# Two small copies a batch, asked for by SyncE instead of ScalarE

## The edit

Both calls of `send_shift`, with the function, leave ScalarE's program for SyncE's. In SyncE's order half 1 of batch i - 1 comes at step 1 ahead of the load of `x_res`, and half 0 of batch i at step 8, behind the 24 copies of step 5. The copies themselves and the semaphores they wait for and raise stay.

```diff
+            def send_shift(n, o):
+
+                sp.wait_ge(shift_saved, 2 * n + o + 1)
+                sp.dma_start(q_stack[n % 4][ROWS:P:32, 2 * o:2 * o + 2, :].bitcast(F32), shift_rows[o][:].bitcast(F32)
+                             ).then_inc(shift_in[o], 16)
...
                     if s == 0 and split_at(i + 1) is not None:
                         load_weights(split_at(i + 1))
+                    if s == 1 and live(i - 1):
+                        send_shift(i - 1, 1)
+                    if s == 8 and live(i):
+                        send_shift(i, 0)
                     if s == 1 and live(i - 3):
...
-            def send_shift(n, o):
-
-                act.wait_ge(shift_saved, 2 * n + o + 1)
-                act.dma_start(q_stack[n % 4][ROWS:P:32, 2 * o:2 * o + 2, :].bitcast(F32), shift_rows[o][:].bitcast(F32)
-                              ).then_inc(shift_in[o], 16)
...
-                    if s == 2 and live(i - 1):
-                        send_shift(i - 1, 1)
...
-                    if s == 8 and live(i):
-                        send_shift(i, 0)
```

## What the kernel has to compute

```python
q1, q2, k1, k2 = (heads(w, 8) for w in (q1_w, q2_w, k1_w, k2_w))   # 16 heads of 8
v = heads(v_w, 16)
att1 = softmax(where(causal, q1 @ k1.T / sqrt(8), -inf))
att2 = softmax(where(causal, q2 @ k2.T / sqrt(8), -inf))
y = (att1 - lam * att2) @ v                  # lam: one number a head
y = (y - mean(y)) / sqrt(var(y) + 1e-5) * (1 - LAMBDA_INIT)
x = layernorm(x + y.reshape(B, T, 256) @ c_w)
top_w, top_i = top_k(x @ gate_w + gate_b, 2)  # 8 experts, softmax over the two
out = sum_e combine[e] * (gelu(x @ w1[e] + b1[e]) @ w2[e] + b2[e])
x = layernorm(x + out + gelu(x @ ws1 + bs1) @ ws2 + bs2)
```

## The kernel as it stood

| what | before |
|---|---|
| median of 3 runs | 1497.32 us |
| profiled execution, its span | 1494.36 us, 1492.6 us |
| busy share: TensorE, VectorE, ScalarE, GpSimd | 85%, 72%, 64%, 61% |
| mean granted TensorE clock | 0.891 |
| the shift rows' copies | 64 of 16 KB, issued by ScalarE, 543 ns each (median) |
| the spreading copies | 768 of 64 KB, issued by SyncE, 672 ns each (median) |
| TensorE's score matmuls waiting for the shift rows' copies | 27.5 us in 10 waits |
| half 0 of the batch shown below: saved, issued | 506.25 us, 508.18 us |

### Its profile

One profiled execution on the slowest core, in us unless ns is written; L12 is line 12 of the kernel. 1 busy time (PEld: TensorE's weight loads), 2 busy tenths in 40 slices (PEclk: granted clock), 3 DMA queues, 4 the chain that ended last, 5 costly groups with the idle time before them and its releaser, 6 DMA issues. The chain is left out here.

```text
span 1492.6 us, 31773 instructions
## 1 busy us (share of the span) xinstructions
PE 1262.9 (85%) x10601; PEld 841.2 (56%) x10601; DVE 1071.2 (72%) x2409; ACT 953.1 (64%) x1484; POOL 908.7 (61%) x1448
## 2 busy tenths in 40 slices
PE   2478989989989989998899998983399999999974
PEld 2244555655555555555555555542277777777643
DVE  4256877787797797697698698641566666667897
ACT  1035776666676676576677666551288887878776
POOL 2014656558867867767777867766404555565576
PEclk9558989989999898899899899785699999999998
DMA  3546563645545663544645544001355666664453
GB/s 56 68 63 79 93 96 92 81 100 88 107 100 93 114 88 101 95 90 106 97 104 100 105 79 80 22 18 43 113 192 201 214 240 222 225 234 152 128 155 106
DMA packets 114154, 169.44 MB, mean 114 GB/s; under 512 B 16101, under 2 KB 64151, under 8 KB 108874
## 3 DMA queue, kind: packets, MB, share of 16 engines
q1 hardware_dynamic: 103626, 149.43, 44.7%
q0 software_dynamic: 9088, 16.94, 4.1%
q10 hardware_dynamic: 1280, 1.05, 0.4%
HBM read 78.83 MB, written 38.97 MB: 79 GB/s over the span
## 5 line engine op out<-in xcount | busy, mean ns | idle before, releaser
L778 DVE TENSOR_REDUCE maxima<-pair 128x2 f32<-128x512 f32 (+1 forms) x768 | 492.9, 683 | 166.2 <-PE pair L971 163.6
L635 ACT ACTIVATE probs<-pair 128x1024 f32<-128x1024 f32 x384 | 392.5, 1022 | 128.8 <-PE pair L960 124.4
L503 POOL TENSOR_SCALAR_AFFINE_SELECT probs<-probs 128x512 f32<-128x512 f32 (+1 forms) x384 | 301.5, 792 | 270.7 <-ACT probs L635 267.4
L952 PE MATMUL pair<-k_stack,q_stack 24*128 24x256 f32 (+1 forms) x2048 | 234.0, 326 | 82.6 <-DVE maxima L778 33.5
L952 PEld LDWEIGHTS pair<-k_stack,q_stack 24*128 24x128 f32 x2048 | 161.1, 201 | 196.0 <-DVE maxima L778 114.4
L1365 POOL DMA_INDIRECT y_dram<-y_row,xin x156 | 154.0, 987 | 153.2 <-DVE y_row L1511 114.0
L960 PE MATMUL pair<-q_stack,k_stack 25*128 25x128 f32 (+1 forms) x2048 | 234.7, 330 | 3.9 <-ACT probs L635 3.9
L1546 DVE TENSOR_TENSOR h_lo<-h,h_hi 128x512 fp32r<-128x512 f32 x220 | 164.8, 753 | 86.2 <-ACT h_hi L1428 86.0
L1010 PE MATMUL pair<-probs,v_aug 128*32 128x512 f32 (+1 forms) x2048 | 217.7, 548 | 0.0
L971 PE MATMUL pair<-causal,ident_bf 128*128 128x256 bf16 (+1 forms) x768 | 192.6, 336 | 0.0
L960 PEld LDWEIGHTS pair<-q_stack,k_stack 25*128 25x128 f32 x2048 | 160.5, 205 | 8.1 <-ACT probs L635 4.3
(11 more groups left out here) (204 smaller groups left out, 2457.7 us busy)
## 6 DMA issues: line engine op xcount, KB each, us to landing
w_block<-w_dram SPq DMA_DIRECT2D x39, 1024.0 KB, 5.0
q_stack<-part_hi SPq DMA_DIRECT2D x256, 64.0 KB
k_stack<-part_hi SPq DMA_DIRECT2D x256, 64.0 KB
xin<-xs_dram SPq DMA_DIRECT2D x39, 260.0 KB, 4.6
q_stack<-part_lo SPq DMA_DIRECT2D x128, 64.0 KB
k_stack<-part_lo SPq DMA_DIRECT2D x128, 64.0 KB
w_block<-y_dram SPq DMA_DIRECT2D x16, 512.0 KB, 4.2
w_dram<-fw_hi SPq DMA_DIRECT2D x9, 512.0 KB, 3.2
```

Source lines behind the costliest of these rows:

```text
L503: nc.gpsimd.affine_select(out=v, in_=v, compare_op=ALU.is_ge, fill=0.0, base=0, pattern=[[0, v.shape[1]], [1, P]], channel_multiplier=-1). ...
L635: nc.scalar.activation(probs[s // 6][:, s % 6].rearrange("p b q -> p (b q)"), exp_pair[:].rearrange("p b q -> p (b q)"), ACT.Exp, scale=SC ...
L778: nc.vector.reduce_max(dst, src, AX.X).then_inc(max_done, 1)
L952: mm(max_bank[(c + b) % 3][:, a * w:(a + 1) * w], q[r, g, at:at + P], k[r, g, m * T:m * T + w], start=(a == 0), stop=False, skip_group_che ...
```

## Forecast, written ahead of the run

Attention was taken to be bound by a loop through half 0's late arrival: 9.2 us more for each of 30 batches (276 us), plus 75 for clock, less most of 25 for half 1, giving 1825 us, range 1735 to 1905.

## Timing with the edit

The kernel now needs 25.7% more time.

The kernel takes 1880.6 us (median of 4 runs, 1874.43 to 1885.87) where the kernel before, timed beside it, takes 1495.46 us: a ratio of 1.2569, 95% interval 1.2515 to 1.2623. The loss of 385 us lies in the attention stage: ScalarE's exponentials start between 90.6 and 1002.6 us before and between 95.2 and 1395.0 us after, and what follows the last of them takes 489 us before and 488 us after.

A forecast was written before the change was run, and what follows sets the result against it.

The forecast's parts named there:

- The cause: SyncE's order in attention: half 0 issued behind 24 spreading copies, at about 521.9 us, 3 us after its consumer wants it.
- The loop: Attention rounds: next spread follows the wait, so 37.5 us a batch against a mean of about 28.3; 276 us over 30 batches.
- The backlog: DMA engines after the spread's last request: they keep on until about 528, so half 0 lands some 6 us later.
- The clock term: TensorE after each stall: lower granted clock costs an estimated 2 to 3 us a batch, 75 us.
- a gain from the second copy: Half 1 on SyncE: issued about 2 us sooner, may return most of the 25 us TensorE waits for it.

## Looking back

### Why the prediction was right, and where its terms were off

The forecast of 1825 us (1735 to 1905) was slower by a fifth; the time was 1880.6 us, slower by a quarter. In what follows the spread is the 24 copies of 64 KB that SyncE asks for in each round; half 0 and half 1 are the two copies of 16 KB a batch that bring the shift rows, which TensorE needs for the scores that go to the exponentials.

**The cause held: one copy behind 24 others.** The reasoning was that half 0, in SyncE's order behind the spread, would be asked for after its reader wants it. The main cause of the 385 us is that place in the order. With half 0 alone given to SyncE there the kernel took 1880.29 us; with half 1 alone given to SyncE, 1500.15 us; with both on SyncE but half 0 behind the first 8 copies only, 1497.61 us. In the trace of the changed kernel TensorE waits 373.5 us for the shift rows, 30 times, where it waited 27.5 us before.

**The loop held.** The spread of the next batch follows the wait, so the wait comes back each round instead of being absorbed once. The forecast put the loop at 37.5 us a round, and 2 to 3 more for the clock, where the kernel before was taken to need 28.3. From the first request of one spread to that of the next, on average of 29 rounds, the traces have 42.1 us after (62.17 to 1282.68 us) and 29.0 before (63.20 to 903.06 us).

**The backlog was the right mechanism, a quarter too small.** The steps "about 0.5 for the copy, about 6 of backlog" put 6.5 us between the spread's last request and the scores. In a round of the changed kernel it was 8.1 us (587.01 to 595.11), and over its 30 rounds 8.7 us on average, from 3.2 to 11.7. That is 2.2 us more in each of 30 rounds, some 65 us. That the bytes in flight set it was tried: with half the bytes in the key stacks' copies it was 2.6 us on average, and the loss was 247 us in place of 385. The same late request by ScalarE's own queue gave nothing back (1883.0 us). By itself the copy is short: in the changed kernel half 1, asked for when the spread is through, has its last semaphore update 1.84 us after the start of its request (median, from the trace's semaphore updates). The backlog is there because the spread's copies are asked for faster than they are carried out: in the changed kernel the requests end at 587.0 us and the DMA share stays at 0.50 to 0.56 until about 593. The Trainium skill, page "DMA: Bandwidth & Descriptors", section "Why a DMA increments its semaphore by 16 and not by 1", says that a transfer is split over as many DMA engines, up to 16, as divides the outermost dimension on both sides. A spreading copy reads 32 rows and writes 8, so by that rule it would use 8 of the 16, an estimate; a share held near one half agrees, though no view here parts the engines.

**The clock term was about right, in part by luck.** From the first scores to the next spread the forecast had 12.9 us, read in one round of the kernel before, and 2 to 3 for the clock: 15.4. In the changed kernel this stretch is 15.27 us in the round shown (595.11 to 610.38), where the granted clock is 0.50 as the scores begin, and 15.38 on average. But in the kernel before it is 13.51 on average, so that it grew by 1.9 us and not by 2.5; the round that was read happened to be short by as much. Over the whole run TensorE is busy 46.6 us longer for the same work.

**The step that failed: a gain from the second copy.** The forecast counted on half 1, asked for some 2 us sooner, to return most of 25 us of waiting. Given to SyncE alone it returned nothing: 1500.15 us beside 1498.87, and TensorE's waits for the shift rows were 28.9 us against 27.5. In the batch looked at its landing goes with the end of the spread and not with its own request: the scores start 10.85 us after the last spreading request when SyncE asked at once, 10.96 us when ScalarE asked 2.4 us later. The forecast had used the backlog for half 0 and forgotten it for half 1. In the changed kernel the waits for half 1 are gone all the same, and they are gone too where ScalarE still asks for half 1 and only half 0 is SyncE's (30 waits, all for half 0). But the loop of 37.5 us has no wait for half 1 in it, while the mean round of the kernel before, against which it was set, includes such waits; so their return was already counted, and the 25 us were taken off a second time.

Without that gain the sum gives 1848 us. The backlog's 65 us come on top, and 20 us go off because a round of the kernel before takes 29.0 us and not 28.3. That makes 1893 us, 13 above the measured time, a rest that is not explained. So the forecast came within 56 us in part because misses of either sign met.

**Left open.** Why a copy of 16 KB does not get past the spread, on either queue, was not tried. In the run where ScalarE's own queue carried the late request (at 586.81 us), none of the copy's packets moved before 590.3 us and all had by 592.1, so that it waited to begin; what held it is not shown.

### What to carry to other kernels

An engine that issues DMA requests in order is a pipeline stage: 24 requests, 0.67 us each in the median, held this one for 18 us, so look for the reader's deadline before a transfer is put behind them, and put the small one with the near deadline first. Where the issuing engine's wait leads back to its own next batch of requests, a late copy costs its lateness in every round. Read the landing from the DMA share too: behind all 24 copies the small one landed about when the backlog ended, and neither a request 2 us sooner inside that backlog nor another engine's queue gained anything here. Behind the first 8 copies only it was in time. And when a forecast sums up a loop, ask of every gain whether the loop has it already.

### What was not expected of the hardware

Asking 2.2 us sooner after the spread's last request for the same 16 KB, half 1 of one batch, did not let the scores that want them start sooner relative to it (10.85 us against 10.96). And a stall costs more than its length: after 14.90 us without work TensorE's granted clock was 0.50 in 595.1 to 599.1 and 0.53 in 599.1 to 601.4, with TensorE busy throughout, and 1.00 behind that. A shorter stall did not cost less clock: with half the bytes in the key stacks' copies the 30 waits for half 0 fell from 12.45 to 6.23 us on average, but TensorE's busy time, for the same 10601 matmuls, was 1323.8 us where the changed kernel has 1309.5 (one profiled execution each).
